# Normalised rows written by ScalarE with scale and bias instead of by VectorE, in two fills and a middle attention

## The chip, the cores and the metric

The kernel runs on one core of a Trainium2 chip. The metric is the device time of one execution in microseconds (us), the median of several runs.

## The reference, cut to what matters

The state has 8 sequences of 512 rows with 128 elements. A two-layer local-attention block (`ffn`) runs twice, with a linear-attention block in the middle. Each gets the normalised state.

```python
def _layernorm(x, axis=-1, eps=1e-05):
    m = jnp.mean(x, axis=axis, keepdims=True)
    v = jnp.var(x, axis=axis, keepdims=True)
    return (x - m) / jnp.sqrt(v + eps)

def _layer(x, wqkv, qs, ksc, wo, lg, lb, w1, b1, w2, b2):     # one layer of _L0_ffn_ref
    q, k, v = jnp.split(shift_token(x) @ wqkv, 3, axis=-1)    # then split into 8 heads of 64
    q, k = rotary_xpos(l2norm(q) * qs, l2norm(k) * ksc)
    x = x + local_attention(q, k, v) @ wo                     # windows of 64, each sees itself and the one before
    h = layer_norm(shift_token(x)) * lg + lb
    a, g = jnp.split(h @ w1 + b1, 2, axis=-1)
    return x + (a * gelu(g)) @ w2 + b2

x = x + 0.5 * _L0_ffn_ref(_layernorm(x), ...)                 # two layers
x = x + _L0_attn_ref(_layernorm(x), ...)                      # linear attention, MLP and residuals
x = x + 0.5 * _L0_ffn_ref(_layernorm(x), ...)                 # two layers
```

## The kernel before

The state X stays in SBUF as 8 sequences of four 128x128 tiles. Each of the two `ffn` passes (f = 0, 1) is a software pipeline over 16 units (2 layers x 8 sequences): body i works on the queries, keys, values and scores of unit i (U0), finishes the attention of unit i-1 (U1) and does the MLP of unit i-2 (U2), in four steps s, one for each tile. The first two bodies of a pass, with no MLP in them, are its fill; in them VectorE also normalises rows of the coming sequences into Y, one sequence at the end of a step (`others`, `first_rows`). SyncE copies such a sequence, shifted by a token, to the buffer from which the next unit starts, once `y_final` counts it. Between the passes comes the middle attention, one sequence per step, where VectorE writes the normalised rows of the residual path at the end of its step; then the middle MLP. In every engine's program the instructions run in the order written, and semaphores order the engines among each other.

Of the kernel before, what the change touches and what calls it, by code (L numbers as in the profile page):

```python
# [23 lines left out]
ALU = mybir.AluOpType  # L24
# [3 lines left out]
P = 128  # L28
# [89 lines left out]
def build(nc, t, out):  # L118
    with ExitStack() as ctx:  # L119
        def sb(name, shape, dt=F32):  # L120
            return ctx.enter_context(nc.sbuf_tensor(name, shape, dt))

        def sem(name):
            return ctx.enter_context(nc.semaphore(name))
# [86 lines left out]
        meanA = sb("meanA", [P, SEQS * TILES])  # L211
        varA = sb("varA", [P, SEQS * TILES])
        rstdA = sb("rstdA", [P, SEQS * TILES])
        rstdB = sb("rstdB", [P, SEQS * TILES])
        tmpA = sb("tmpA", [P, 3, SEQS * TILES])
        aden = sb("aden", [P, TILES, AH])
# [32 lines left out]
        hn_ready, h2T_ready, h2T_evac = sem("hn_ready"), sem("h2T_ready"), sem("h2T_evac")  # L249
        w1_in, w1_ready, g_done, yT_done = sem("w1_in"), sem("w1_ready"), sem("g_done"), sem("yT_done")  # L250
        b2_added, w2_ready, ff_evac = sem("b2_added"), sem("w2_ready"), sem("ff_evac")
        a_ln = sem("a_ln")

        ax1, astat, achain, an1, ay, aqk, abd, aden_done, aatt, aadd, an2, aout, ares, afin = (
            sem(n) for n in ("ax1", "astat", "achain", "an1", "ay", "aqk", "abd", "aden_done", "aatt", "aadd", "an2", "aout", "ares", "afin"))
# [195 lines left out]
        def middle_act(act):  # L451
            def rows_out(ready, count, done):

                act.wait_ge(ready, count)
                nc.scalar.activation(n1T[:, :], ps[:, 0, :], ACT.Identity, bias=ab[:, :], scale=ag[:, :]).then_inc(done, 1)

            def attention(j, cur, nxt, prev):
                if cur:
                    act.wait_ge(pv, j + 1)
                    nc.scalar.copy(vA[:, :, 0:D], ps[:, 3, :].rearrange("p (t d) -> p t d", t=TILES)).then_inc(ev, 1)  # L460
                if prev:
                    act.wait_ge(pattT, j)
                    nc.scalar.copy(attT, ps[:, 4, :]).then_inc(eattT, 1)
                if nxt:
                    rows_out(pn1T, j + 2, en1T)
                if cur:
                    act.wait_ge(pqT, j + 1)
                    nc.scalar.copy(qpT, ps[:, 4, :]).then_inc(eqT, 1)

            def mlp(k, par, cur, nxt, prev):  # L470
                if cur:
                    for c in range(AFC):
                        act.wait_ge(pw1, AFC * k + c + 1)
                        nc.scalar.activation(hA[par][:, c, :], ps[:, 1 + c, :], ACT.Gelu, bias=ba1[:, c:c + 1]).then_inc(egelu, 1)
                if nxt:
                    rows_out(pn2T, k + 2, en2T)
                if prev:
                    act.wait_ge(aout, k)
                    nc.scalar.activation(out2, out2, ACT.Gelu).then_inc(eout, 1)

            rows_out(pn1T, 1, en1T)
            attention_steps(act, attention)
            nc.scalar.preload_act_table_set("gelu_and_others")
            rows_out(pn2T, 1, en2T)
            mlp_steps(act, mlp)
            nc.scalar.preload_act_table_set("natural_log_exp_and_others")

        def middle_dve(dve):
            seq_of = lambda src, j: src[:, bass.ds(j, 1), :].rearrange("p a n -> p (a n)")
# [5 lines left out]
            def attention(j, cur, nxt, prev):  # L495
                if prev:
                    for b in range(2):
                        dve.wait_ge(pnum, 2 * (j - 1) + b + 1)
                        nd = ps[:, 6 + b, 0:2 * (P + AH)].rearrange("p (t c) -> p t c", t=2)
                        nc.vector.reciprocal(aden[:, 2 * b:2 * b + 2, :], nd[:, :, P:P + AH]).then_inc(aden_done, 1)  # L500
                    for b in range(2):
                        nd = ps[:, 6 + b, 0:2 * (P + AH)].rearrange("p (t c) -> p t c", t=2)
                        dve.wait_ge(aden_done, 2 * (j - 1) + b + 1)
                        nc.vector.tensor_tensor(att[:, 2 * b:2 * b + 2, :].rearrange("p t (h d) -> p t h d", h=AH),
                                                nd[:, :, 0:P].rearrange("p t (h d) -> p t h d", h=AH),
                                                aden[:, 2 * b:2 * b + 2, :].unsqueeze(3).to_broadcast([P, 2, AH, ADH]), ALU.mult).then_inc(aatt, 1)
                if nxt:
                    dve.wait_ge(pn1T, j + 1)
                    attention_in(j + 1)
                if cur:  # L510
                    for b in range(2):
                        dve.wait_ge(pqk, 2 * j + b + 1)
                        nc.vector.tensor_scalar(qkA[:, 2 * b:2 * b + 2, :].rearrange("p t c -> p (t c)"), ps[:, 1 + b, :], 0.0, 0.001,
                                                ALU.max, ALU.add).then_inc(aqk, 1)
                if prev:

                    dve.wait_ge(pwo, j)
                    dve.wait_ge(ay, TILES * j)
                    nc.vector.tensor_tensor(seq_of(Y4, j - 1), ps[:, 3, :], seq_of(Y4, j - 1), ALU.add).then_inc(aadd, 1)
                if cur:  # L520

                    dve.wait_ge(pkv, j + 1)
                    nc.vector.tensor_tensor(bd[:, 0:P], ps[:, 5, 0:D], blockmask[:, 0:P], ALU.mult).then_inc(abd, 1)
                    nc.vector.tensor_scalar(bd[:, P:P + AH], blockmask[:, P:P + AH], ps[:, 5, D:D + 1], None, ALU.mult).then_inc(abd, 1)
                    rows(X, j, rstdA, lambda n: tile_of(Y, j, n), ay)
                if prev:
                    dve.wait_ge(aadd, j)
                    row_stats(Y, j - 1)
# [40 lines left out]
            nc.vector.tensor_tensor(rb, rb, ra, ALU.mult).then_inc(achain, 1)  # L569
            dve.wait_ge(achain, c + 1)  # L570
            attention_in(0)
            attention_steps(dve, attention)

            dve.wait_ge(astat, STATS0 + 2 * ALL)
# [6 lines left out]
            dve.wait_ge(astat, STATS0 + 3 * ALL)  # L581
            ln_chain(dve, achain, c + 1 + CHAIN, st, m, v, ra, d, 1e-5)
            dve.wait_ge(achain, c + 1 + 2 * CHAIN)

        def shifted_rows(sp, dst, u, done):

# [285 lines left out]
        def _(act):  # L872
            def body(f, i, U0, U1, U2):
# [13 lines left out]
                for s in range(TILES):  # L887
# [74 lines left out]
                        nc.scalar.copy(oT[:, :, :], bT[0].rearrange("p (b c) -> p b c", b=PAIRS)).then_inc(oT_evac, 1)  # L962
                    if s == 1 and U2:
                        gelu(0, bV, 1)

            def state_rows(f, i):

# [12 lines left out]
            def after_first():  # L980
                act.wait_ge(late_in, 16 * LATE)
                for l in range(1, DEPTH):
                    split(l)
                act.wait_ge(cvec, 2)

            for f in range(2):
                state_rows(f, 0)
                pipeline(act, lambda i, *parts: body(f, i, *parts), {0: after_first} if f == 0 else {})
                if f == 0:
                    middle_act(act)  # L990
# [3 lines left out]
        def _(dve):  # L994
# [139 lines left out]
            def after_first():  # L1134

                dve.wait_ge(hidden_in, 16 * HIDDEN)
                dve.wait_ge(late_in, 16 * LATE)
                dve.wait_ge(cpe, 1)
                for l in range(DEPTH):
                    for h in range(2):  # L1140
                        c = 6 * l + 3 * h
                        nc.vector.tensor_tensor(b1[:, l, 3 * h:3 * h + 2], b1[:, l, 3 * h:3 * h + 2], bM[:, c:c + 2], ALU.add)
                        rows2 = CH[2][1]
                        b = nc.vector.tensor_tensor(b1[0:rows2, l, 3 * h + 2:3 * h + 3], b1[0:rows2, l, 3 * h + 2:3 * h + 3],
                                                    bM[0:rows2, c + 2:c + 3], ALU.add)
                b.then_inc(cvec, 2)
                for l in range(DEPTH):
                    nc.vector.tensor_scalar(w1all[:, l, :], w1raw[:, l, :], lng[:, l:l + 1], None, ALU.mult).then_inc(tables_set, 1)
                for l in range(1, DEPTH):
                    rope_tables(l)  # L1150
                first_rows(0, 2)

            def others(f, i, s):

                if f == 0 and i == 0:
# [7 lines left out]
                    if s == 3:  # L1163
# [1 line left out]
                        dve.wait_ge(astat, STATS0)  # L1165
                        ln_chain(dve, achain, 0, statsA[:, lo:, :], meanA[:, lo:], varA[:, lo:], rstdA[:, lo:], tmpA, 1e-5)
                        dve.wait_ge(achain, CHAIN0)
                elif f == 0:
                    for j in range(3 + s, 4 + s if s < 3 else SEQS):
                        first_rows(f, j)  # L1170
                elif TILES * i + s + 1 < SEQS:
                    first_rows(f, TILES * i + s + 1)

            def first_norm(n):

# [1 line left out]
                ln_rows(dve, LN_OPS * n, lambda m: X[:, n * TILES + m, :], lambda m: Y[:, n * TILES + m, :], 1e-5, (a_ln, 1))  # L1177
                dve.wait_ge(a_ln, TILES * (n + 1))
                dve.sem_inc(y_final, 1)

            def first_rows(f, j):

                rows(X, j, rstdA, lambda n: tile_of(Y, j, n), a_ln)
                dve.wait_ge(a_ln, TILES * (SEQS * f + j + 1))
                dve.sem_inc(y_final, 1)


            for z in (kT[:, :, 0:WINDOW], Vm[0:WINDOW, 0, :],
                      yst[0:1, 0, D // 2:D], h2[0:1, 0, D // 2:D]):
# [14 lines left out]
            state_rest(0, 0)  # L1204
            for f in range(2):
                if f == 1:
                    first_rows(1, 0)
                    state_rest(1, 0)
                pipeline(dve, lambda i, *parts: body(f, i, *parts), {0: after_first} if f == 0 else {})
                residuals(f, SEQS - 1, SEQS)  # L1210
                if f == 0:
                    middle_dve(dve)
# [120 lines left out]
```

## Time and profile before

| | |
|---|---|
| three runs, us | 1660.19 (median), 1652.91, 1663.8 |
| the profiled execution's own time, us | 1660.39 |
| its span in the trace, us | 1658.6 |
| granted clock of TensorE, mean | 0.949 |
| busy: TensorE matmul / weight load | 88% / 67% |
| busy: VectorE / ScalarE / GpSimd | 69% / 69% / 57% |

The span is what the trace shows of one execution; the busy shares are averages over stages with different limits. In forty slices of the span, tenths busy (9 is 90% or more); PEclk is the granted TensorE clock in tenths:

```profile
PE   4669999999999999945869578999999999999984
DVE  7996777777777777625745598777777777777752
ACT  2558888888888888831235256888888888888872
POOL 3456777777777777710000156777777777777761
PEclk8799999999999999975979789999999999999998
```

A slice is 41.5 us. The first fill lies in the first three slices, the middle part from about the 18th to the 23rd, the second fill in the 23rd and the 24th. DVE is VectorE, ACT is ScalarE, POOL is GpSimd, PE is TensorE.

### The profile page before, as it was taken

The numbers are of one execution on the slowest core, as the hardware profiler recorded it, in microseconds if no ns is written. First come the engines' busy times: TensorE is split into PE (matmuls) and PEld (weight loads), VectorE is DVE, ScalarE is ACT, GpSimd is POOL, SyncE is SP. The second block draws the span as 40 slices with busy tenths as digits, with TensorE's granted clock in tenths as the row PEclk, the third lists the DMA queues.
The fourth block names the chain that finished last, engine by engine and source line by source line (L and its number), as shares of the span: only waits on it lengthen the run. The fifth ranks groups of instructions, "written<-read, shape, count | busy, mean of one in ns | idle before, by whom it ended". The sixth has DMA issues, their size and how long they took to land. (4 is left out here: it accounts for less than half of the span.)

```text
span 1658.6 us, 42935 instructions
## 1 busy us (share of the span) xinstructions
PE 1455.9 (88%) x14872; PEld 1103.4 (67%) x14872; DVE 1149.2 (69%) x2380; ACT 1141.2 (69%) x3509; POOL 952.9 (57%) x838
## 2 busy tenths in 40 slices
PE   4669999999999999945869578999999999999984
PEld 2557777777777777724857356777777777777762
DVE  7996777777777777625745598777777777777752
ACT  2558888888888888831235256888888888888872
POOL 3456777777777777710000156777777777777761
PEclk8799999999999999975979789999999999999998
DMA  5111111111111111100000111111111111111111
GB/s 206 24 38 37 44 44 45 44 43 44 43 43 43 43 43 41 36 15 0 0 1 0 23 30 45 44 43 43 43 43 43 43 43 43 43 43 43 38 29 66
DMA packets 94277, 67.46 MB, mean 41 GB/s; under 512 B 73232, under 2 KB 73360, under 8 KB 94096
## 3 DMA queue, kind: packets, MB, share of 16 engines
q1 hardware_dynamic: 94224, 66.76, 15.6%
q8 instruction: 32, 0.52, 0.1%
q14 instruction: 21, 0.17, 0.0%
HBM read 7.34 MB, written 2.10 MB: 6 GB/s over the span
## 5 line engine op out<-in xcount | busy, mean ns | idle before, releaser
L1228 POOL TENSOR_TENSOR rot<-t,rot 128x512 f32<-128x512 f32 x256 | 327.4, 1279 | 189.8 <-DVE rot L1026 189.8
L1237 POOL TENSOR_TENSOR rot<-rot,rn 128x1024 f32<-128x1024 f32 x128 | 244.6, 1911 | 295.3 <-DVE rn L1045 288.6
L905 ACT ACTIVATE pr<-ps,nmax 128x128 f32<-128x128 f32 x1024 | 361.7, 379 | 67.0 <-DVE nmax L1065 67.0
L1255 POOL TENSOR_TENSOR pr<-pr,rs 128x512 f32<-128x512 f32 x256 | 261.3, 1042 | 94.2 <-DVE rs L1101 94.2
L1023 DVE TENSOR_TENSOR t<-ps,ropeL 128x512 f32<-128x512 f32 x256 | 175.5, 686 | 80.1 <-ACT sq L912 72.2
L679 PE MATMUL ps<-h2T,w 128*128 128x512 f32 (+1 forms) x384 | 211.1, 647 | 16.4 <-ACT h2T L948 6.6
L691 PE MATMUL ps<-wqkv_hi,hT_hi 128*128 (+1 forms) x384 | 200.8, 523 | 26.8 <-DVE rot L1026 15.4
L905 ACT ACTIVATION_READ_ACCUMULATOR pr<-ps,nmax 128x1 f32 x1024 | 222.8, 218 | 0.0
L1065 DVE TENSOR_REDUCE nmax<-ps 128x8 f32<-128x1024 f32 x128 | 156.3, 1221 | 62.4 <-PE ps L755 62.1
L820 PE MATMUL ps<-pT,Vm 128*64 128x64 f32 x2048 | 136.5, 231 | 45.1 <-DVE pT L1050 40.9
L1026 DVE TENSOR_TENSOR rot<-ps,ropeL 128x512 f32<-128x512 f32 x256 | 174.4, 681 | 0.0
L1007 DVE SCALAR_TENSOR_TENSOR yT<-ps,cols,gS 128x512 f32<-128x512 f32 (+1 forms) x96 | 71.6, 746 | 136.7 <-PE ps L679 134.3
L691 PE MATMUL ps<-wqkv_hi,hT_lo 128*128 (+1 forms) x384 | 156.4, 407 | 0.0
L691 PE MATMUL ps<-wqkv_lo,hT_hi 128*128 (+1 forms) x384 | 155.7, 406 | 0.0
L1059 DVE TENSOR_REDUCE ss<-sq 128x16 f32<-128x1024 f32 x128 | 154.8, 1210 | 0.0
L820 PEld LDWEIGHTS ps<-pT,Vm 128*64 128x64 f32 x2048 | 110.9, 140 | 64.7 <-issue 57.6
L755 PEld LDWEIGHTS ps<-kT,qT 64*64 64x64 f32 x4096 | 111.4, 132 | 61.0 <-issue 61.0
L698 PE MATMUL ps<-ids,rot 128*128 128x128 f32 x1024 | 142.3, 278 | 6.3 <-POOL rot L1237 4.8
L698 PEld LDWEIGHTS ps<-ids,rot 128*128 128x128 f32 x1024 | 120.5, 143 | 40.4 <-POOL rot L1237 14.2
L755 PE MATMUL ps<-kT,qT 64*64 64x128 f32 x4096 | 141.3, 275 | 5.1 <-ACT qT L920 2.1
L705 PE MATMUL ps<-ids,pr 128*128 128x128 f32 x1024 | 145.6, 281 | 0.0
L795 PE MATMUL ps<-wo,oT 128*128 (+1 forms) x1024 | 136.3, 276 | 5.3 <-DVE hT_lo L1108 5.3
(150 smaller groups left out, 2899.3 us busy)
## 6 DMA issues: line engine op xcount, KB each, us to landing
Vm<-Vs SPq DMA_DIRECT2D x224, 128.0 KB, 2.3
w<-w1all SPq DMA_DIRECT2D x32, 341.0 KB, 2.6
yst<-Y SPq DMA_DIRECT2D x32, 128.0 KB
h<-Y SPq DMA_DIRECT2D x32, 128.0 KB
yst<-Y SPq DMA_DIRECT2D x32, 112.0 KB
h<-Y SPq DMA_DIRECT2D x32, 112.0 KB
out<-X SPq DMA_DIRECT2D x8, 256.0 KB, 2.0
Y<-in_wqkv SPq DMA_DIRECT2D x2, 768.0 KB, 7.7
```

Of the source, the lines that this page charges most:

```text
L679: nc.tensor.matmul(bank[0:rows, :], w1[:, h * HID + off:h * HID + off + rows], h2T[:, :], start=True, stop=True).then_inc(w1_ready, 1)
L691: mm = nc.tensor.matmul((bQ, bK, bV)[n], h[:, s * P:(s + 1) * P], w[:, layer, n * INNER:(n + 1) * INNER].rearrange("p a n -> p (a n)"), st ...
L698: mm = nc.tensor.transpose(bT[n][:, c * P:(c + 1) * P], rot[:, ts, n, c * P:(c + 1) * P], eye[:, :])
L755: mm = nc.tensor.matmul(bS[h][toks, pair * P:(pair + 1) * P], qT[head, pair, toks], kT[head, pair, ts * P + w * WINDOW:ts * P + w * WINDOW ...
L820: mm = nc.tensor.matmul(bT[0][head, pair * P + w * WINDOW:pair * P + (w + 1) * WINDOW], (Vs if w else Vm)[:, tp, pair * P + h * DH:pair * ...
L905: e = nc.scalar.activation(pr[:, ts % 2, b, :], bS[h][:, pair * P:(pair + 1) * P], ACT.Exp, bias=nmax[:, 4 * h + pair:4 * h + pair + 1], a ...
L1023: nc.vector.tensor_tensor(t1[:, n, :, :], bank.rearrange("p (h d) -> p h d", h=HEADS), cosines.unsqueeze(1).to_broadcast([P, HEADS, DH]), ...
L1026: nc.vector.tensor_tensor(rot[:, s, n, :].rearrange("p (h c d) -> p h c d", h=HEADS, c=2), bank.rearrange("p (h c d) -> p h c d", h=HEADS, ...
L1065: nc.vector.tensor_reduce(nmax[:, :], bS2, AX.X, ALU.max, negate=True).then_inc(nmax_ready, 1)
L1228: nc.gpsimd.tensor_tensor(rot[:, s, n, :], t1[:, n, :, :].rearrange("p h d -> p (h d)"), rot[:, s, n, :], ALU.add).then_inc(added[n], 1)
L1237: nc.gpsimd.tensor_tensor(both, both, rn[:, tn // 2, (tn % 2) * 2 * HEADS:(tn % 2 + 1) * 2 * HEADS] .unsqueeze(2).to_broadcast([P, 2 * HEA ...
L1255: nc.gpsimd.tensor_tensor(p4, p4, rs[:, 4 * b:4 * b + 4].unsqueeze(2).to_broadcast([P, 4, P]), ALU.mult).then_inc(pn_done, 1)
```

## The change

VectorE computes a vector `shiftA` = -mean * rstd after each chain that yields means and inverse deviations. ScalarE then writes the normalised tiles as `Identity(scale * x + bias)` with scale `rstdA` and bias `shiftA`, where VectorE subtracted the mean and multiplied. In the fills this covers sequences 2 to 7 of the first pass and all 8 of the second; in the middle attention it covers the rows of the residual path (`ay`). ScalarE waits for `shiftA_set`, writes the rows at the end of its step, waits until they are complete, and counts `y_final`. The first two sequences of the first pass, the other normalised rows of the middle attention (`an1`) and those of the middle MLP stay on VectorE.

```diff
+        shiftA = sb("shiftA", [P, SEQS * TILES])
...
# middle_act, attention: after the copy of qpT
                     nc.scalar.copy(qpT, ps[:, 4, :]).then_inc(eqT, 1)
+                    act.wait_ge(shiftA_set, 2)
+                    scaled_rows(act, j, ay)
...
+        def shifts(lo):
+            nc.vector.scalar_tensor_tensor(shiftA[:, lo:], meanA[:, lo:], -1.0, rstdA[:, lo:], ALU.mult, ALU.mult).then_inc(shiftA_set, 1)
+
+        def scaled_rows(act, j, done):
+            for n in range(TILES):
+                nc.scalar.activation(tile_of(Y, j, n), tile_of(X, j, n), ACT.Identity, bias=col_of(shiftA, j, n),
+                                     scale=col_of(rstdA, j, n)).then_inc(done, 1)
...
# middle_dve, attention
                     nc.vector.tensor_scalar(bd[:, P:P + AH], ...).then_inc(abd, 1)
-                    rows(X, j, rstdA, lambda n: tile_of(Y, j, n), ay)
...
# middle_dve: before the attention, and after the last chain
             attention_in(0)
+            shifts(0)
             attention_steps(dve, attention)
...
             dve.wait_ge(achain, c + 1 + 2 * CHAIN)
+            shifts(0)
...
# ScalarE, end of step s of body i
                     if s == 1 and U2:
                         gelu(0, bV, 1)
+                    if f == 0 and isinstance(i, int) and i == 1:
+                        for j in range(3 + s, 4 + s if s < 3 else SEQS):
+                            first_rows(0, j)
+                    elif f == 1 and isinstance(i, int) and i < 2 and TILES * i + s + 1 < SEQS:
+                        first_rows(1, TILES * i + s + 1)
+
+            def first_rows(f, j):
+                act.wait_ge(shiftA_set, 1 if f == 0 else 3)
+                scaled_rows(act, j, a_ln)
+                act.wait_ge(a_ln, TILES * (SEQS * f + j + 1))
+                act.sem_inc(y_final, 1)
...
# ScalarE, after the first body
                 act.wait_ge(cvec, 2)
+                first_rows(0, 2)
...
             for f in range(2):
+                if f == 1:
+                    first_rows(1, 0)
                 state_rows(f, 0)
...
# VectorE: after the first body, in others() and at the start of the second pass
                     rope_tables(l)
-                first_rows(0, 2)
...
                         dve.wait_ge(achain, CHAIN0)
-                elif f == 0:
-                    for j in range(3 + s, 4 + s if s < 3 else SEQS):
-                        first_rows(f, j)
-                elif TILES * i + s + 1 < SEQS:
-                    first_rows(f, TILES * i + s + 1)
+                        shifts(lo)
...
-            def first_rows(f, j):
-                rows(X, j, rstdA, lambda n: tile_of(Y, j, n), a_ln)
-                dve.wait_ge(a_ln, TILES * (SEQS * f + j + 1))
-                dve.sem_inc(y_final, 1)
...
                 if f == 1:
-                    first_rows(1, 0)
                     state_rest(1, 0)
```

## Rows read from the trace of the kernel before

**Rows 1.** Timeline of VectorE in the first fill; columns start, length, engine, line, [idle<-releaser].

```profile
99.48 0.20 DVE L1101 RECIPROCAL rs<-sums 128x8 f32<-128x8 f32 x1 [0.98 <-ACT pr L905]
99.60 3.53 DVE L347 TENSOR_SCALAR Y<-X,meanA,rstdA 128x128 f32<-128x128 f32 x4
103.34 0.69 DVE L1023 TENSOR_TENSOR t<-ps,ropeL 128x512 f32<-128x512 f32 x1 [0.21 <-DVE Y L347]
```

**Rows 2.** Timeline of ScalarE in the first fill, then in the MLP of unit 0.

```profile
98.96 0.40 ACT L905 ACTIVATE pr<-ps,nmax 128x128 f32<-128x128 f32 x1
...
99.30 0.62 ACT L962 COPY oT<-ps 128x512 f32<-128x512 f32 x1
100.74 0.60 ACT L912 ACTIVATE sq<-ps 128x512 f32<-128x512 f32 x1 [0.82 <-PE ps L691]
...
129.82 1.65 ACT L942 ACTIVATE hn<-h,shift,rstd 128x128 f32<-128x128 f32 x4
```

**Rows 3.** Timeline of all engines in the middle attention, one sequence.

```profile
801.20 1.11 DVE L347 TENSOR_SCALAR Y<-X,meanA,rstdA  x4
...
805.31 0.59 ACT L460 COPY vA<-ps 128x512 f32<-128x512 f32 x1 [4.77 <-PE ps L390]
```

More of the change, by code:

```diff
@@ L251, in build @@
         b2_added, w2_ready, ff_evac = sem("b2_added"), sem("w2_ready"), sem("ff_evac")
-        a_ln = sem("a_ln")
+        a_ln, shiftA_set = sem("a_ln"), sem("shiftA_set")
         ax1, astat, achain, an1, ay, aqk, abd, aden_done, aatt, aadd, an2, aout, ares, afin = (
```

## The prediction

> Over the span TensorE is 88% busy, but the change acts in the two fills and in the middle attention, and each has another limit. In an early iteration of a fill the step goes round between ScalarE and VectorE. VectorE takes the reciprocal of the sums, writes four normalised tiles of the next sequence in 3.53 us, and only then turns the keys [rows 1]. The same four tiles take 1.11 us in the middle attention [rows 3], where GpSimd is idle; in the fills GpSimd works beside them.
>
> The change takes these rows off VectorE and puts them into the same circle on ScalarE. ScalarE ends its exponentials at 99.36, copies oT, and waits for work [rows 2]; VectorE turns 4.0 us after the exponentials [rows 1]. Afterwards about 0.5 us of copy, 1.65 us of rows (the like-shaped rows that ScalarE writes already, [rows 2]), some 0.2 us until they are seen complete, and 0.6 us of squares stand there; the key and query copies now come late as well, which costs some 0.3 us. That is 3.2 us for 4.0 us: a gain of 0.8 us a step.
>
> Fourteen sequences move in the fills. Eight ordinary ones give 6.4 us; two whose rows took 4.6 to 5.0 us give 4.4 us; the two written back to back (3.89 and 3.56 us) give 4 us; the one behind the first iteration's tables gives perhaps 1.5 us; the first of the second fill is exposed and loses 1 us, since ScalarE is slower there than VectorE and must be told first. Together 15 us. The middle attention gives nothing: VectorE waits there for TensorE, and ScalarE has 4.77 us free in each sequence [rows 3].
>
> The strongest way to a slower time: beside GpSimd ScalarE's rows stretch to 1 us a tile as VectorE's do, the circle grows by 1 us in each of fourteen steps, and the time is about 1675 us.
>
> I predict 1645 us, 1631 to 1657 us: faster by over 1% with chance 0.44, within 1% 0.50, slower by over 1% 0.06.

## The result, and the profile after

| | before | after |
|---|---|---|
| median of five runs, us | 1660.19 (1652.91 to 1663.80) | 1640.61 (1636.70 to 1641.37) |
| ratio, 95% interval | | 0.9884 (0.9863 to 0.9906) |
| the profiled execution's own time / its span, us | 1660.39 / 1658.6 | 1640.35 / 1638.6 |

The changed kernel is 1.2% faster. This is the head of its profile page, busy us of each engine and then tenths busy in forty slices:

```profile
PE 1447.4 (88%) x14872; PEld 1096.7 (67%) x14872; DVE 1095.3 (67%) x2295; ACT 1171.6 (72%) x3597; POOL 951.4 (58%) x838
...
PE   4689999999999999945879489999999999999984
...
DVE  6767777777777777635645457777777777777752
ACT  2588888888888888831445378888888888888872
POOL 3467777777777777710000157777777777777761
PEclk8799999999999999976979789999999999999998
```

VectorE lost 53.9 us of busy time (1149.2 to 1095.3) and ScalarE gained 30.4 us (1141.2 to 1171.6). Neither sum says what that is worth. For that, a mark that both traces have is followed through time: the instruction of VectorE that takes the row maxima of a tile's scores, one per step, 128 in all. The table gives the time between marks.

| stretch | before, us | after, us | gained |
|---|---|---|---|
| to the first maxima of body 1, pass 1 | 72.52 | 72.11 | 0.4 |
| first fill: six steps from there | 70.35 | 62.84 | 7.5 |
| the rest of pass 1, up to its last maxima | 559.99 | 559.95 | 0.0 |
| drain of pass 1 (its end, where no new unit starts), up to the first residual | 26.86 | 25.24 | 1.6 |
| residuals, middle attention | 118.96 | 118.02 | 0.9 |
| middle MLP, start of pass 2 up to its first maxima | 107.37 | 106.88 | 0.5 |
| second fill: eight steps from there | 87.44 | 80.33 | 7.1 |
| the rest of pass 2, up to its last maxima | 560.38 | 560.17 | 0.2 |
| drain of pass 2, to the end | 54.73 | 53.06 | 1.7 |

The loops between the fills and the drains, 1120 us, did not change. Fourteen and a half of twenty microseconds come from fourteen steps; nine of these hold the rows of ten sequences, and the other four sequences are written ahead of the marks. One of the steps, on VectorE and on ScalarE, in the first fill, in the changed kernel; it answers to [rows 1] and to the first lines of [rows 2]:

```profile
96.52 0.20 DVE L1130 RECIPROCAL rs<-sums 128x8 f32<-128x8 f32 x1 [1.18 <-ACT pr L919]
99.30 0.69 DVE L1052 TENSOR_TENSOR t<-ps,ropeL 128x512 f32<-128x512 f32 x1 [2.57 <-ACT sq L926]
```

```profile
95.99 0.41 ACT L919 ACTIVATE pr<-ps,nmax 128x128 f32<-128x128 f32 x1
...
96.33 0.63 ACT L976 COPY oT<-ps 128x512 f32<-128x512 f32 x1
96.80 1.70 ACT L498 ACTIVATE Y<-X,shiftA,rstdA 128x128 f32<-128x128 f32 x4
98.67 0.60 ACT L926 ACTIVATE sq<-ps 128x512 f32<-128x512 f32 x1 [0.17 <-ACT Y L498]
```

The exponentials end at 96.40 us and VectorE turns the keys (L1052) at 99.30: 2.9 us later, where it was 4.0 us. VectorE is no longer busy in that gap: it sits idle for 2.57 us until ScalarE's squares (L926), and those stand behind ScalarE's rows (L498) with 0.17 us of waiting for the rows to complete. The step's limit has moved to ScalarE.

The timeline of the middle attention after the change, both engines in one sequence, answers to [rows 3]:

```profile
798.66 1.65 ACT L498 ACTIVATE Y<-X,shiftA,rstdA  x4
...
803.53 0.59 ACT L461 COPY vA<-ps 128x512 f32<-128x512 f32 x1 [3.22 <-PE ps L391]
```

ScalarE's rows fit into its wait for TensorE, of which 3.22 us are left.

### The profile page after: what moved, and what is told of

Read it like the earlier page. It is cut to its first block and busy times, and to the rows that moved or that the text cites. A ratio compares the mean times of both kernels' runs of the same rounds, so it can differ in the third digit from the quotient of the medians.

```text
span 1638.6 us, 42938 instructions
## 1 busy us (share of the span) xinstructions
PE 1447.4 (88%) x14872; PEld 1096.7 (67%) x14872; DVE 1095.3 (67%) x2295; ACT 1171.6 (72%) x3597; POOL 951.4 (58%) x838
## 5 line engine op out<-in xcount | busy, mean ns | idle before, releaser
L1052 DVE TENSOR_TENSOR t<-ps,ropeL 128x512 f32<-128x512 f32 x256 | 175.2, 685 | 102.3 <-ACT sq L926 87.7
L951 ACT COPY pT<-ps 128x512 f32<-128x512 f32 x96 | 56.2, 585 | 117.7 <-PE ps L719 117.7
```

Source lines behind the costliest of these rows:

```text
L1052: nc.vector.tensor_tensor(t1[:, n, :, :], bank.rearrange("p (h d) -> p h d", h=HEADS), cosines.unsqueeze(1).to_broadcast([P, HEADS, DH]), ...
```

## Why the rows were slow on VectorE: the two traces

Before the change the same four tiles took VectorE 1.11 us in the middle attention [rows 3] and 3.53 us in the fill [rows 1]. The timeline of GpSimd (POOL) in the kernel before, beside the rows that ran from 99.60 to 103.13 us:

```profile
99.76 2.04 POOL L1255 TENSOR_TENSOR pr<-pr,rs 128x512 f32<-128x512 f32 x2 [2.61 <-DVE rs L1101]
101.76 1.29 POOL L1228 TENSOR_TENSOR rot<-t,rot 128x512 f32<-128x512 f32 x1
```

GpSimd's three instructions end at about 100.8, 101.8 and 103.05 us. The second, third and fourth tile's instruction of VectorE end some 0.1 us after these, at 100.88, 101.88 and 103.13. So here one row instruction passes for each instruction of GpSimd. Over both fills the rows of the fourteen sequences took 1.12 to 4.97 us each, and those of eleven 3.5 us or more. The clearest pair in the trace of the kernel before is one instruction each, with 24 elements per partition on VectorE's side; both engines, first fill:

```profile
58.01 3.42 POOL L1275 TENSOR_TENSOR wqkv_lo<-Y,wqkv_hi 128x1536 fp32r<-128x1536 f32 x1
58.01 3.45 DVE L303 TENSOR_SCALAR meanA<-tmpA 128x24 f32<-128x24 f32 x1
```

The same line takes 0.17 us, with 32 elements, where GpSimd is idle. The Trainium skill, in SBUF — State Buffer, section Who interferes with whom, has the rule: VectorE and GpSimd share one pair of SBUF ports, a scale-type instruction of VectorE (`tensor_scalar`) can take that pair when its operands meet certain conditions, and whoever comes second is blocked until the other's instruction is over, while ScalarE has ports of its own. The traces agree: 3.45 us against 0.17 on VectorE; ScalarE's rows take 1.65 to 1.70 us beside a busy GpSimd and 1.65 us beside an idle one.

## The experiments

Two theories of the gain were put against each other. A: the rows were dear on VectorE because each waits for an instruction of GpSimd, so what counts is to leave that wait. B: VectorE is the busy engine of the fills, and only taking work off it helps. Four kernels ran on one chip beside the kernel before, whose median there was 1659.66 us.

### Rows left on VectorE, in a form that GpSimd does not hold up (`unblocked`)

The edit to the kernel before, in the fills only:

```diff
-                rows(X, j, rstdA, lambda n: tile_of(Y, j, n), a_ln)
+                for n in range(TILES):
+                    nc.vector.tensor_reduce(tile_of(Y, j, n), tile_of(X, j, n).unsqueeze(2), AX.X, ALU.max).then_inc(a_ln, 1)
```

> The kernel before, with one edit: in the two fills VectorE still writes the rows of each next sequence, at the same place in its program, four instructions of 128x128 each, but as a reduction over a last dimension of one element, which is a plain copy (the normalisation itself is left out). In the traces reductions of VectorE from SBUF keep their length beside GpSimd (1.21 us for 1024 elements, everywhere), while the scale-and-subtract rows take 3.5 to 5.0 us for four tiles in the fills and 1.11 us in the middle, where GpSimd is idle. Theory A, the rows were dear because each waits for a GpSimd instruction to end: four tiles take 1.0 to 1.4 us, VectorE turns the keys 1.3 to 1.8 us after the exponentials (4.0 us before, 2.9 us with ScalarE's rows), and the time is 1625 to 1637 us, below the 1640.6 us of the changed kernel. Theory B, VectorE is the busy engine of the fills and any work of its own in that place costs the step, so that only another engine helps: 1650 to 1660 us.

Measured: 1628.1 us (1625.26 to 1629.15), ratio 0.981 (0.9768 to 0.9853). The timeline of VectorE in its first fill, and of GpSimd beside it:

```profile
93.45 0.20 DVE L1101 RECIPROCAL rs<-sums 128x8 f32<-128x8 f32 x1 [0.97 <-ACT pr L905]
93.58 0.81 DVE L1184 TENSOR_REDUCE Y<-X 128x128 f32<-128x128 f32 x4
94.60 0.69 DVE L1023 TENSOR_TENSOR t<-ps,ropeL 128x512 f32<-128x512 f32 x1 [0.21 <-ACT sq L912]
```

```profile
93.74 2.04 POOL L1256 TENSOR_TENSOR pr<-pr,rs 128x512 f32<-128x512 f32 x2 [0.40 <-DVE rs L1101]
```

Four tiles take 0.81 us beside the same instruction of GpSimd that stretched them to 3.53 us. The keys are turned 1.3 us after the exponentials end (93.33 to 94.60). With the rows still written by VectorE the kernel is 12.5 us faster than the changed kernel, so B falls. The arithmetic that is left out does not explain this: the full rows take 1.11 us where GpSimd is idle, 0.3 us more a sequence, which is an estimated 4 us for fourteen. Where GpSimd is idle, at the start of the second pass, the plain copies take 0.87 us, so GpSimd does not lengthen them. The expectation's other number, 1.0 to 1.4 us for the rows, was a little high.

### ScalarE's rows written twice (`doubled`)

The edit to the changed kernel, at the head of `first_rows`:

```diff
+                for n in range(TILES):
+                    nc.scalar.activation(spare[:, n, :], tile_of(X, j, n), ACT.Identity, bias=col_of(shiftA, j, n),
+                                         scale=col_of(rstdA, j, n))
                 scaled_rows(act, j, a_ln)
```

> The changed kernel, with ScalarE's rows in both fills written twice, the first time into a spare buffer. Theory A, ScalarE's rows stand in the circle from the exponentials to the next squares: the delay from the exponentials to the turned keys grows from 2.9 to about 4.6 us, each of some 12 exposed sequences costs 1.65 us more, and the time is 1656 to 1663 us, so that the gain is given back. Rival C, the steps of the fills are now set by TensorE or GpSimd and ScalarE has room: at most 6 us more, 1641 to 1647 us.

Measured: 1660.8 us (1658.38 to 1667.77), ratio 1.0021 (0.9998 to 1.0044): the gain is given back. The timeline of ScalarE, and then of VectorE, in its first fill:

```profile
100.90 0.63 ACT L977 COPY oT<-ps 128x512 f32<-128x512 f32 x1
101.36 1.70 ACT L990 ACTIVATE spare<-X,shiftA,rstdA 128x128 f32<-128x128 f32 x4
102.92 1.67 ACT L499 ACTIVATE Y<-X,shiftA,rstdA 128x128 f32<-128x128 f32 x4
104.76 0.60 ACT L927 ACTIVATE sq<-ps 128x512 f32<-128x512 f32 x1 [0.17 <-ACT Y L499]
```

```profile
105.39 0.69 DVE L1056 TENSOR_TENSOR t<-ps,ropeL 128x512 f32<-128x512 f32 x1 [4.09 <-ACT sq L927]
```

The second set of rows costs 1.56 us (101.36 to 102.92), and VectorE's wait for the squares grows from 2.57 to 4.09 us, by as much. Single-sequence steps of the first fill take 11.43, 11.78 and 11.44 us where the changed kernel's take 9.91, 10.10 and 9.94. ScalarE's rows stand in the circle in full; ScalarE has no room there, although it is busy only 72% of the span, in this kernel as in the changed one.

### The middle attention's rows alone on ScalarE (`middle_only`)

The edit to the kernel before (`shiftA` is computed once, ahead of the middle attention):

```diff
                     nc.scalar.copy(qpT, ps[:, 4, :]).then_inc(eqT, 1)
+                    act.wait_ge(shiftA_set, 1)
+                    for n in range(TILES):
+                        nc.scalar.activation(tile_of(Y, j, n), tile_of(X, j, n), ACT.Identity, bias=col_of(shiftA, j, n),
+                                             scale=col_of(rstdA, j, n)).then_inc(ay, 1)
...
-                    rows(X, j, rstdA, lambda n: tile_of(Y, j, n), ay)
```

> The kernel before, with the rows of the middle attention alone on ScalarE; the rows of both fills stay on VectorE. Theory A: the period of a sequence in the middle attention stays 8.11 us, since TensorE sets it and VectorE waits for TensorE; only the last sequences gain, some 0.6 us; the time is 1656 to 1661 us, as before. Rival D, the middle attention brings a good part of the 19.6 us, through VectorE's shorter step: 1650 us or less.

Measured: 1662.96 us (1655.21 to 1664.77), ratio 1.0013 (0.9990 to 1.0036): no gain. The timeline of VectorE in its middle attention, the same line in two sequences:

```profile
801.24 0.69 DVE L524 TENSOR_TENSOR Y<-ps,Y 128x512 f32 x1 [1.96 <-PE ps L408]
809.35 0.69 DVE L524 TENSOR_TENSOR Y<-ps,Y 128x512 f32 x1 [1.96 <-PE ps L408]
```

The period is 8.11 us, as before. VectorE's shorter step turns into a longer wait for TensorE: 1.96 us where the kernel with the middle rows on VectorE waits 1.1 to 1.2. Only the last sequence is shorter, 7.87 us against 8.61 before. The median lies 2 us above the expected range and 3.3 us above that of before; the interval of the ratio includes 1.

### The fills' rows alone on ScalarE (`fills_only`)

The edit to the changed kernel:

```diff
-                    act.wait_ge(shiftA_set, 2)
-                    scaled_rows(act, j, ay)
...
# middle_dve, attention, at the old place
+                    rows(X, j, rstdA, lambda n: tile_of(Y, j, n), ay)
```

> The changed kernel, with the rows of the middle attention put back on VectorE; the rows of both fills stay on ScalarE. Theory A, all of the gain but some 0.6 us is made in the fills: 1638 to 1643 us. Rival D, the middle attention brings a good part: 1648 us or more. In the drains at the end of either pass the time depends on the granted clock of TensorE there, which was 0.79 in the first drain before (711 to 719 us) and 1.00 after the change; if that is a matter of where in time the drain falls, it will differ among these kernels without following the edit.

Measured: 1643.55 us (1639.4 to 1643.93), ratio 0.9897 (0.9865 to 0.9930). The median lies half a microsecond above the expected range. The fills' steps are those of the changed kernel (9.92, 10.10, 9.93 us in the first), and the last sequence of the middle attention takes 8.60 us again. The fills make the gain.

## Why the prediction held in direction and size, and where its terms were off

The cause is in the fills. With ScalarE writing the rows of the fills alone the kernel took 1643.55 us, of 1659.66 before on the same chip; with ScalarE writing those of the middle attention alone it took 1662.96 us, no gain that can be measured. VectorE's rows were slow in the fills because GpSimd worked beside them: four tiles took 3.53 us there and 1.11 us where GpSimd is idle. With the rows still on VectorE, but written as a plain copy (without the normalisation) by a reduction that GpSimd does not hold up, four tiles took 0.81 us in the fill, and the kernel took 1628.1 us. The change was a way around that wait, and not a relief of an overloaded engine.

**The circle.** A step of a fill is as long as a circle of waits between ScalarE and VectorE. The prediction counted a part of it, from the end of ScalarE's exponentials to VectorE's turned keys: 3.2 us of ScalarE's work and waits, late copies of keys and queries included, for 4.0 us with VectorE's rows, so 0.8 us a step. The trace after has 2.9 us up to the turned keys, and the next maxima come 0.2 us later behind them (2.76 us for 2.54), because those copies are now late: 3.1 us for the 3.2 predicted. Another 0.2 us was not in the sum. The exponentials begin 1.46 us after the maxima where it was 1.25, because ScalarE is still copying pT, the transposed weights of the attention, for which it had waited 1.82 us on TensorE:

```profile
93.10 0.58 ACT L951 COPY pT<-ps 128x512 f32<-128x512 f32 x1 [1.82 <-PE ps L719]
```

So two ordinary steps of the first fill went from 10.57 and 10.59 us to 9.91 and 9.94, a gain of 0.65. In the second fill ordinary steps gained 1.3, 0.0, 0.4 and 0.7; in the one without a gain the keys are turned 1.5 us sooner after the exponentials, but these begin 1.1 us later after the maxima. That the rows are in the circle in full was shown by writing them twice: 1660.8 us, the gain gone. The way to a slower time, in which GpSimd stretches ScalarE's rows to 1 us a tile, did not come about: four tiles took 1.65 to 1.70 us in the fills.

**Terms that were mis-sized.** The prediction had eight ordinary sequences, 6.4 us together, and two whose rows took 4.6 to 5.0 us, 2.2 us each. The trace before has three such (4.96, 4.64 and 4.97 us), and one whose rows took only 2.09 us had been counted as ordinary. The six ordinary steps above gained 3.8 us; two sequences ahead of the first maxima of the second fill, those of 2.09 and 4.64 us, gained 1.5 us together; those of 4.96 and 4.97 us gained 2.1 us each (12.20 to 10.10 in the first fill). That is 9.5 us for 10.8. The sequence behind the first iteration's tables was given 1.5 us and gained 0.4: VectorE turns the keys 2.8 us earlier and then sits idle for 2.29 us until TensorE has the scores. The two sequences written back to back were given 4 us; their step gained 3.1 (14.91 to 11.85). The loss of 1 us at the start of the second pass, where nothing hides the rows, was 0.7 us with the fills' rows alone moved, and 1.0 us in the changed kernel, counted from the last addition of the middle attention to the start of the second pass.

**What was not foreseen in the fills.** The step after the last rows gained as well, though it has none: 1.0 us in the first fill and 2.5 us in the second. There TensorE had been waiting for VectorE, and its granted clock fell. The timeline of TensorE in that step of the second fill, before:

```profile
1012.93 2.04 PE L795 MATMUL ps<-wo,oT 128*128 128x128 f32 x8 [3.36 <-DVE hT_lo L1108]
```

and after:

```profile
997.36 1.13 PE L809 MATMUL ps<-wo,oT 128*128 128x128 f32 x8 [1.03 <-DVE hT_lo L1137]
```

Eight products take 2.04 us behind an idle time of 3.36 us, and 1.13 us behind one of 1.03. The granted clock (last column but two, as a share of the full 2.4 GHz) over these steps, before and then after:

```profile
1009.00:1022.00 13.00, 9.64 (x93) 7.86 (x95) 8.75 (x17) 7.17 (x25) 7.91 (x6) 0.74 0.24 63
```

```profile
995.40:1004.30 8.90, 7.87 (x100) 6.25 (x100) 6.91 (x13) 6.97 (x25) 5.86 (x5) 1.00 0.14 30
```

From 1012 to 1018 us, before, it was 0.50, the lower level of 1.2 GHz.

So the stretches of the fills gave about 15.5 us net (0.4, 7.5, 0.5 and 7.1 in the table of marks), for 15 predicted. That they agree is in part luck: 3.5 us that were not foreseen stand against terms that gave less than they were given. A time within 1% of before had the larger chance, 0.50 against 0.44 for a faster one; the measured 1.2% is outside it.

**The middle attention.** It was predicted to give nothing, as VectorE waits there for TensorE. It gave 0.9 us in the trace, most of it in its last sequence (8.61 to 7.97 us). There TensorE waits for VectorE, 1.56 us before and 1.06 after, so VectorE's shorter step counts. Otherwise the reason holds: the period of a sequence stays 8.11 us.

**The drains.** The other 3.3 us fall into the two drains, the ends of the passes, where no new unit starts and which the change does not touch. Here TensorE's clock differed at the same instructions; windows of the drain of pass 1, before and then after:

```profile
711.00:719.00 8.00, 7.44 (x54) 4.46 (x54) 2.21 (x4) 3.14 (x4) 0.08 (x1) 0.79 0.01 2
```

```profile
703.00:711.00 8.00, 6.59 (x60) 4.44 (x61) 3.00 (x5) 3.13 (x4) 0.13 (x1) 1.00 0.01 2
```

This drain took 26.7 to 26.9 us in the three kernels whose first fill was as slow as before or slower (the kernel before, the one with the middle's rows alone moved, and the one that writes ScalarE's rows twice), with a clock of 0.79 in these eight microseconds of it. It took 25.2 us, with a clock of 1.00, in the three with a faster first fill (the changed kernel, the one with the fills' rows alone moved, and the one with plain copies on VectorE). The last drain ran from 53.1 to 57.5 us with no such order: 55.7 us with the plain copies, the fastest kernel of all, and 57.5 us with the middle's rows alone moved. What decides on which side a drain falls was not settled, so these 3.3 us are not shown to be the change's own.

## What to carry to other kernels

Compare the length of one and the same instruction in a stage where GpSimd works and in one where it is idle: 3.53 against 1.11 us for the same four tiles pointed to the cause, and busy shares (69% for VectorE and for ScalarE) did not show it. An instruction of VectorE that waits for GpSimd may be cheaper in another form on the same engine than on another engine: a plain copy took 0.81 us, ScalarE's rows 1.65 us and a place in its order. A form that also normalises and is not held up was not tried. Before moving work, find the circle of waits that sets the step, and count the work where it lands with the waits in front of the next instruction there.

## What the runs showed of the hardware

A scale-type instruction of VectorE with 24 elements per partition took 3.45 us beside a GpSimd instruction of 3.42 us; in the kernel with the middle's rows alone moved, where it began just as that GpSimd instruction ended, it took 0.17 us. A reduction of VectorE over SBUF, 128 elements per partition, took 0.2 us a tile beside GpSimd (0.81 us for four) as beside an idle one (0.87 us); the Trainium skill says in SBUF — State Buffer, section Who interferes with whom, that such reductions never contend on this chip, and the run agrees. The `Identity` of ScalarE with scale and bias from SBUF took some 0.4 us per 128x128 tile in a row of four, with GpSimd at work (1.65 to 1.70 us) or idle (1.65 us). The granted clock of TensorE fell within one fill step, in which TensorE had been idle for 3.36 us: it was 0.50 of full speed, 1.2 GHz, from 1012 to 1018 us, and 0.74 as the mean over the 13 us of the step's window.
